# Key work two tiles ahead, and a rotation summed before its transpose, in a local-attention layer on eight cores

### Which function is being tuned?

```python
def _layer(x, wqkv, qs, ksc, wo, lg, lb, w1, b1, w2, b2):
    h = shift_token(x)
    q, k, v = jnp.split(h @ wqkv, 3, axis=-1)
    q, k, v = (to_heads(q), to_heads(k), to_heads(v))
    q = l2norm(q) * qs
    k = l2norm(k) * ksc
    q, k = rotary_xpos(q, k)          # q * cos * scale + rotate_half(q) * sin * scale; k the same, divided by scale
    o = local_attention(q, k, v)      # own window of 128 and the one before, causal
    x = x + o.transpose(0, 2, 1, 3).reshape(b, n, INNER) @ wo
    h = shift_token(x)
    h = (h - h.mean(-1)) / jnp.sqrt(h.var(-1) + 1e-05) * lg + lb
    a, g = jnp.split(h @ w1 + b1, 2, axis=-1)
    return x + (a * jax.nn.gelu(g, approximate=False)) @ w2 + b2
```

### What was edited?

The two parts of a rotation are added by one more operation, on VectorE for queries and the halo's keys, on POOL for the other keys, and the sum is transposed once. The keys of tile t+2 are projected, squared, summed and normalised in step t and rotated behind it; those of tile t+1 are transposed right after the scores of step t. The projections of values and queries (t+1) and keys (t+2) follow, all ahead of the transposes of the probabilities. The hidden tile's transpose moves one tile further ahead (t+3), the keys of tile 2 go to bank 3, which the second half of the scores of step 1 uses, and the weight splits of POOL come one step earlier. ScalarE and VectorE get new orders.

```diff
...
         def k_bank(t):
-            return ps[5] if t else ps[0]
+            return ps[{0: 0, 2: 3}.get(t, 5)]
...
                         tab[:, l, t:t + 1, 1, 1, a * 32:a * 32 + 32].to_broadcast((P, H, 32)), ALU.mult)
-                ins.then_inc(k_prod, 1)
+                ins.then_inc(k_turned, 1)
+                pool.wait_ge(k_turned, n + 1)
+                pool.tensor_tensor(rot[:, 1, 0, :], rot[:, 1, 0, :], rot[:, 1, 1, :], ALU.add).then_inc(k_prod, 1)
...
             for l in range(LAYERS):
-                for t in range(1, T):
-                    if t == T - 1:
+                if l:
+                    invert_k(l, 1)
+                rotate_keys(l, 1)
+                invert_q(l, 1)
+                invert_k(l, 2)
+                rotate_keys(l, 2)
+                if l:
+                    split_attn(l, (3,))
+                for t in range(1, T - 1):
+                    if t == T - 2:
                         group_rstd(l, 0)
-                    if t > 1 or l:
-                        invert_k(l, t)
-                    rotate_keys(l, t)
-                    invert_q(l, t)
-                    if l and t == 1:
-                        split_attn(l, (3,))
-                    if t in (2, 3):
-                        split_w1(l, 2 * t - 4, W1_PIECES)
-                        split_w1(l, 2 * t - 3, W1_PIECES)
-                    if t == 4:
+                    invert_q(l, t + 1)
+                    if t + 2 < T:
+                        invert_k(l, t + 2)
+                        rotate_keys(l, t + 2)
+                    if t in (1, 2):
+                        split_w1(l, 2 * t - 2, W1_PIECES)
+                        split_w1(l, 2 * t - 1, W1_PIECES)
+                    if t == 3:
                         split_w2(l)
...
                     copy_o(l, t - 1)
-                square_k(l, t + 1)
                 exps(l, t, 0)
+                round_k(l, t + 1)
                 exps(l, t, 1)
                 copy_v(l, t + 1)
+                square_q(l, t + 1)
                 copy_pT(l, t, 0)
+                if t + 2 < T:
+                    square_k(l, t + 2)
                 copy_pT(l, t, 1)
-                square_q(l, t + 1)
-                if t + 2 < T:
-                    copy_hT(l, t + 2)
                 round_q(l, t + 1)
-                round_k(l, t + 1)
+                if t + 3 < T:
+                    copy_hT(l, t + 3)
...
                 round_q(l, 1)
+                if l == 0:
+                    square_k(l, 2)
                 round_k(l, 1)
+                if l:
+                    square_k(l, 2)
+                copy_hT(l, 3)
                 for t in range(1, T - 1):
...
                 for hp in range(HP):
-                    for a in range(2):
-                        mm = pe.matmul(bank[:, hp * P:(hp + 1) * P], rot[:, i, a, hp * P:(hp + 1) * P],
-                                       ident[:, :], start=(a == 0), stop=(a == 1), is_transpose=True)
+                    mm = pe.transpose(bank[:, hp * P:(hp + 1) * P], rot[:, i, 0, hp * P:(hp + 1) * P], ident[:, :])
                 mm.then_inc(done, 1)
...
                 add_mask(l, t, 0)
-                add_mask(l, t, 1)
                 if t > 1:
+                    add_mask(l, t, 1)
                     pe.wait_ge(q_hi, q_before(l, t) + 1)
                     pe.wait_ge(q_lo, q_before(l, t) + 1)
                     spread_linv(l, t - 1)
                 score(l, t, 0)
+                if t == 1:
+                    pe.wait_ge(khat_ready, kv_before(l, 2) + 1)
+                    add_mask(l, t, 1)
                 score(l, t, 1)
             def step(l, t):
                 masks_and_scores(l, t)
+                transpose_k(l, t + 1)
+                if t + 2 < T:
+                    pe.wait_ge(hTlo_ready, kv_before(l, t + 2) + 1)
+                project_v(l, t + 1)
                 if t > 1:
                     pe.wait_ge(on_ready, q_before(l, t - 1) + 1)
                 project_q(l, t + 1)
-                project_v(l, t + 1)
+                if t + 2 < T:
+                    pe.wait_ge(k_lo, kv_before(l, t + 1) + 1)
+                    project_k(l, t + 2)
                 transpose_p(l, t, 0)
                 transpose_p(l, t, 1)
                 pe.wait_ge(v_ready, kv_before(l, t + 1) + 1)
                 if t > 1:
                     project_out(l, t - 1)
+                transpose_q(l, t + 1)
                 weigh(l, t, 0)
-                if t + 2 < T:
+                weigh(l, t, 1)
+                if t + 3 < T:
                     if t > 1:
-                        transpose_h(l, t + 2, x_attn, q_before(l, t))
+                        transpose_h(l, t + 3, x_attn, q_before(l, t))
                     else:
-                        transpose_h(l, t + 2, None, 0)
-                transpose_q(l, t + 1)
-                transpose_k(l, t + 1)
-                weigh(l, t, 1)
-                if t + 2 < T:
-                    pe.wait_ge(k_lo, kv_before(l, t + 1) + 1)
-                    project_k(l, t + 2)
+                        transpose_h(l, t + 3, None, 0)
...
             transpose_q(0, 1)
+            pe.wait_ge(v_ready, 2)
+            project_k(0, 2)
             transpose_k(0, 1)
-            pe.wait_ge(k_lo, kv_before(0, 1) + 1)
-            project_k(0, 2)
+            transpose_h(0, 3, hTlo_ready, 3)
             for l in range(LAYERS):
...
                 if more:
-                    pe.wait_ge(k_lo, kv_before(l + 1, 1) + 1)
+                    pe.wait_ge(hid_ready, (l + 1) * NG * NM)
                     project_k(l + 1, 2)
+                    transpose_h(l + 1, 3, v_ready, kv_before(l + 1, 1) + 1)
...
-            def rotate(l, t, i, src, done):
+            def rotate(l, t, i, src, n, turned, done):
...
                         tab[:, l, t:t + 1, i, 1, a * 32:a * 32 + 32].to_broadcast((P, H, 32)), ALU.mult)
-                ins.then_inc(done, 1)
+                ins.then_inc(turned, 1)
+                dve.wait_ge(turned, n + 1)
+                dve.tensor_tensor(rot[:, i, 0, :], rot[:, i, 0, :], rot[:, i, 1, :], ALU.add).then_inc(done, 1)
             def rotate_queries(l, t):
                 n = q_before(l, t)
                 dve.wait_ge(q_proj, n + 1)
                 dve.wait_ge(qT_ps, n)
-                rotate(l, t, 0, ps[4][:, :], q_prod)
+                rotate(l, t, 0, ps[4][:, :], n, q_turned, q_prod)
             def rotate_halo_keys():
                 dve.wait_ge(khat_ready, 1)
-                rotate(0, 0, 1, khat[:, :], k_prod)
+                rotate(0, 0, 1, khat[:, :], 0, k_turned, k_prod)
...
+                row_max(l, t, 0)
                 if t > 1:
                     normalise_o(l, t - 1)
-                sum_k(l, t + 1)
-                row_max(l, t, 0)
                 row_max(l, t, 1)
+                split_k(l, t + 1)
                 if t == T - 2:
                     tile_stats(l, 0, (0, 1))
                     group_var(l, 0)
+                rotate_queries(l, t + 1)
                 if t > 1:
                     split_oT(l, t - 1)
-                normalise_keys(l, t + 1)
-                rotate_queries(l, t + 1)
+                sum_q(l, t + 1)
+                if t + 2 < T:
+                    sum_k(l, t + 2)
                 if t > 1:
                     add_to_state(l, t - 1)
-                sum_q(l, t + 1)
                 if t == T - 2:
                     group_apply(l, 0)
-                if t + 2 < T:
-                    split_hT(l, t + 2)
                 invert_sums(l, t)
                 split_q(l, t + 1)
-                split_k(l, t + 1)
+                if t + 2 < T:
+                    normalise_keys(l, t + 2)
+                if t + 3 < T:
+                    split_hT(l, t + 3)
...
             split_q(0, 1)
+            sum_k(0, 2)
             split_k(0, 1)
+            normalise_keys(0, 2)
+            split_hT(0, 3)
             for l in range(LAYERS):
...
                     add_output(l, 5)
+                    sum_k(l + 1, 2)
+                    split_hT(l + 1, 3)
+                    normalise_keys(l + 1, 2)
...
```

More of the change, by code:

```diff
@@ L266, in program @@
         q_squared, q_summed, q_clipped, q_inverted = sems("q_squared q_summed q_clipped q_inverted")
-        q_prod, khat_ready, k_prod, qT_ps, kT_ps, q_hi, q_lo, k_hi, k_lo = sems(
-            "q_prod khat_ready k_prod qT_ps kT_ps q_hi q_lo k_hi k_lo")
+        q_turned, q_prod, khat_ready, k_turned, k_prod, qT_ps, kT_ps, q_hi, q_lo, k_hi, k_lo = sems(
+            "q_turned q_prod khat_ready k_turned k_prod qT_ps kT_ps q_hi q_lo k_hi k_lo")
         scored, maxed, bias_ready, exped, pT_ps, pTA_ready, pTB_ready, pv_done = sems(
```

### What did one profiled run look like?

The page is one execution under the profiler, slowest core; times in us unless marked ns, Lnnn a source line. Parts: engine busy times, 40 slices in busy tenths (PEclk is TensorE's granted clock), DMA queues, the critical chain, the costliest instruction groups (busy, mean ns, idle before and its releaser), DMA issues.

```text
span 327.0 us, 5451 instructions; the slowest of 8 cores (322.5 to 327.1 us)
## 1 busy us (share of the span) xinstructions
PE 273.6 (84%) x1944; PEld 225.8 (69%) x1944; DVE 206.5 (63%) x544; ACT 154.9 (47%) x359; POOL 164.0 (50%) x156
## 2 busy tenths in 40 slices
PE   0785778666979898978997999989898989897995
PEld 0554754555766777767886899867677767786995
DVE  2157687683647767678476845655757578577571
ACT  1465630441574748465924262383838384932220
POOL 2135732294267675764035348559493946024540
PEclk9998599595899999999998999999999999998999
DMA  6899400000000000005002000340000000000101
GB/s 154 215 313 318 133 4 0 0 1 3 1 0 2 10 0 10 0 9 195 11 8 64 2 0 3 93 165 0 11 0 0 10 1 10 2 9 8 34 0 49
DMA packets 9778, 15.12 MB, mean 46 GB/s; under 512 B 1470, under 2 KB 8267, under 8 KB 9752
## 3 DMA queue, kind: packets, MB, share of 16 engines
q1 hardware_dynamic: 9464, 14.62, 14.6%
q0 software_dynamic: 288, 0.16, 0.5%
HBM read 13.63 MB, written 0.66 MB: 44 GB/s over the span
## 4 chain that ended last, share of the span: by engine, by line
PE 43%; DVE 18%; ACT 15%; POOL 10%; issue 9%; DMA 4%; SPq 1%; POOLq 0%; ACTq 0%; DVEq 0%
PE ps L1058 11%; ACT probs L688 9%; PE ps L906 5%; PE ps L923 5%; PE ps L1068 4%; DMA xq<-x_seq 4%; PE ps L979 3%; PE ps L997 3%; POOL rn L471 3%; POOL w_lo L514 2%; PE ps L941 2%; POOL w_hi L509 2%; PE ps L964 2%; DVE ssum L1315 2%; DVE rowmax L1374 2%
## 5 line engine op out<-in xcount | busy, mean ns | idle before, releaser
L688 ACT ACTIVATE probs<-ps,negmax,rn 128x256 f32<-128x256 f32 x80 | 43.9, 568 | 32.0 <-DVE negmax L1378 32.0
L906 PE MATMUL ps<-attn_hi_sb,xT 128*128 128x512 f32 x128 | 47.0, 425 | 3.7 <-DVE kL L1365 3.7
L471 POOL TENSOR_TENSOR rn<-ssum,minus_half 128x8 f32<-128x8 f32 x21 | 35.2, 1674 | 24.6 <-DVE ssum L1319 24.2
L540 POOL TENSOR_TENSOR hidl<-hid,hidh 114x256 fp32r<-114x256 f32 (+3 forms) x24 | 21.2, 883 | 48.8 <-DVE hidh L1475 48.8
L906 PEld LDWEIGHTS ps<-attn_hi_sb,xT 128*128 128x128 f32 x128 | 25.4, 199 | 12.0 <-DVE kL L1365 5.6
L964 PE MATMUL ps<-ident,probs 128*128 128x128 f32 x160 | 24.1, 281 | 9.9 <-ACT probs L688 9.8
L1058 PE MATMUL ps<-hnTh,w_hi 128*114 128x256 f32 (+3 forms) x96 | 30.8, 320 | 0.6 <-DVE hnTl L1462 0.6
L1058 PE MATMUL ps<-hnTl,w_hi 128*114 128x256 f32 (+3 forms) x96 | 29.7, 309 | 0.0
L1058 PE MATMUL ps<-hnTh,w_lo 128*114 128x256 f32 (+3 forms) x96 | 29.7, 309 | 0.0
L964 PEld LDWEIGHTS ps<-ident,probs 128*128 128x128 f32 x160 | 17.5, 140 | 16.6 <-ACT probs L688 15.5
L1374 DVE TENSOR_REDUCE rowmax<-ps 128x2 f32<-128x512 f32 x40 | 27.3, 682 | 1.7 <-PE ps L954 1.7
(11 more groups left out here) (162 smaller groups left out, 711.9 us busy)
## 6 DMA issues: line engine op xcount, KB each, us to landing
attn_w<-wqkv SPq DMA_DIRECT2D x2, 1536.0 KB, 15.9
w_flat<-w SPq DMA_DIRECT2D x2, 1364.0 KB
w_in<-w SPq DMA_DIRECT2D x2, 570.0 KB
xq<-x_seq SPq DMA_DIRECT2D x2, 512.0 KB, 8.9
attn_w<-wo SPq DMA_DIRECT2D x2, 512.0 KB, 9.5
rows<-rows SPq DMA_DIRECT2D x1, 769.0 KB
xw<-xw SPq DMA_DIRECT2D x1, 768.0 KB, 9.3
state<-x_own SPq DMA_DIRECT2D x1, 768.0 KB, 18.6
```

Source lines behind the costliest of these rows:

```text
L471: pool.tensor_tensor(rn[:, t % 2, c], ssum[:, c], minus_half[:, 0:H], ALU.pow).then_inc(inverted, 1)
L540: pool.tensor_tensor(hidl[0:MW[m], m, 0:width], hid[0:MW[m], m, 0:width], f32(hidh[0:MW[m], m, 0:width]), ALU.subtract).then_inc(hid_lo, 1)
L688: act.activation(probs[:, a, i, :], ps[2 * a + i // 2][:, (i % 2) * D:(i % 2 + 1) * D], ACT.Exp, scale=rn[:, t % 2, H + h:H + h + 1], bias ...
L906: mm = pe.matmul(bank[:, :], xT[:, a, c, at:at + P], wqkv_s[b][:, c, i * INNER:(i + 1) * INNER], start=(c == n == 0), stop=(c == DC - 1 an ...
```

### How fast was the old version?

| what | value |
|---|---|
| median of 3 runs | 329.82 us (329.26 to 339.33) |
| the profiled execution | 329.5 us; span 327.0 us |
| busy share of the span: PE, DVE, ACT, POOL | 84%, 63%, 47%, 50% |
| one step (109 to 126 us): PE, DVE, ACT, POOL busy | 15.67, 11.34, 10.17, 11.83 us |
| the same step: value and query projections on PE | 119.17 to 122.05 us |
| the same step: key projection on PE | 114.63 to 116.15 us |
| the same step: rotation of queries on DVE | 678 ns, then 2 of 412 ns |
| the same step: keys normalised on DVE | 683 ns |
| the same step: squares of queries on ACT, sum on DVE | 670 ns; 682 and 340 ns |

### Did it help?

New time over old: 1.071, so slower.

The change made the kernel slower: 357.38 us (354.78 to 359.86, 4 runs) against 334.04 us (329.26 to 339.33, 4 runs) of the kernel before; the ratio is 1.071 with a 95% interval of 1.057 to 1.086, from executions of 350.83 to 354.78 us (3) against 329.26 and 329.82 us. Some executions show a lower granted clock on part of the cores and take longer, as all seven of the kernel before did beside the first four experiments (335.71 to 338.93 us), so for these four the text goes by the spans of the dies (medians of four cores) in which no core did: 324.3 us for the kernel before, 346.0 us for the changed one. The profiled execution took 354.78 us; its slowest core spans 353.0 us, and the medians of the two dies are 345.8 and 346.0 us, where they were 324.4 and 325.0.

What follows compares the result with a forecast made beforehand. The prediction took a ring through POOL, about 15.6 us a step, to bound the middle attention steps, above TensorE's 14.2. Sum: 329.8 - 8.5 (layer 1) - 2 (layer 2) = 319.3 us; predicted 319 us, range 311 to 326.

Steps and rivals of the forecast that it cites:

- The failed step: Attention steps of both layers: middle steps fall from 17.0 to about 15.6 us, saving 8.5 us in layer 1, 2 in layer 2.
- Row maxima ahead of the key sums: Attention steps: with four pieces of TensorE work under the exponentials, this should end the waits, some 1.5 us.
- TensorE's own limit: Steady attention steps: with transposes halved and waits gone, TensorE alone would allow about 14.2 us a step.
- The start of a layer: First attention steps: 3 us saved in layer 1; in layer 2 about 3.5 us lost, 5 to 6 won later.
- The ring through POOL: Attention steps: key transpose, projections, query work, squares, powers, key normalising, rotation and sum, 15.3 us, some 15.6 with hand-overs.
- The sums: Rotations in the attention steps: POOL's added sum costs about 1.3 us; halving the rotated tiles' transposes frees about 0.9 us.
- The rival: Every attention step: POOL late with keys, TensorE waits for it, both layer starts pay: 333 us; slower by over 2%, 0.05.

Runs made afterwards that it cites:

- the first four experiments: POOL's weight splits cut in the changed kernel (343.67 us) and in the kernel before (336.57 us); the new order alone (345.45 us); the sums alone (342.82 us).

### Why was the prediction wrong?

Measured: the kernel went from about 330 us to about 353 us, a ratio of 1.071, where 319 us were forecast. Steps are told for one core, the same in every profile, which lost 20.1 us from the scores of the first step to those of the last; a die's span is the median of its four cores.

**Main cause.** VectorE's operations with two SBUF inputs, and its casts and scalar operations from SBUF, stand still while POOL multiplies, adds or subtracts in SBUF, and the change lays the two onto each other. The two-column product that makes the negated row maxima took 0.16 us in all 40 instances before and 0.69 us in the mean after, up to 2.82 us, which ended with POOL's 2.92 us weight split. With POOL's splits of the feed-forward weights cut to one column each, step 4 of layer 2 fell from 21.8 to 17.9 us and step 3 from 16.6 to 15.6, and the median span of a die from 346.0 to 336.8 us, 9.2 of the 21.7 us that the change had cost; the same cut in the kernel before moved it from 324.3 to 324.0. The rest of the loss is told below: the start of a layer, the added sums, TensorE's clock behind its waits. When the splits were held back until the maxima were done, with all work kept, the product was back at 0.16 us in the median, but cast and subtraction of the attention output went from 0.42 and 0.69 us to 1.54 and 2.00 us, and the ratio was 1.081. By the Trainium skill, "SBUF — State Buffer", section "Who interferes with whom", the two engines share a port pair as an exclusive lock: a VectorE operation with two SBUF inputs, or a copy or cast in a mode of two ports, contends with a GpSimd operation that reads SBUF, and the one that starts first blocks the other. Beside POOL's products, sums and splits the trace agrees, down to the common end at 289.5 us; beside its powers it doesn't, as the product took 0.16 us while a power ran for 1.64 us.

**The failed step.** The prediction took every duration from the old order and laid it into the new one, and so subtracted 8.5 us for layer 1 and 2 us for layer 2, which lost 8.1 and 11.0 us instead. "Row maxima ahead of the key sums" was to end the waits for exponentials, at no price on VectorE. In the old order the maxima fell where POOL was idle or in a power; nothing in the sum asked what POOL does at the new place. Step 4, for which at most 15.6 us were forecast, and less if the last steps reached TensorE's own limit, took 21.6 and 21.8 us (16.3 before); part of that is TensorE's clock, granted at 0.50 for some 2 us behind its waits.

**The start of a layer.** I said the maximum of layer 2's first step would slip by 2.7 us and the step cost 3.5 us: the mechanism held, the size was 5.2 us (15.8 to 21.0). For layer 1 I counted 3 us won ahead of the first scores and nothing lost; the first scores came 1.9 us earlier on this core and 0.6 us in the mean of all eight, and the step behind them was 2.5 us longer. With the sum and the power of tile 2's keys off the chain the first steps took 16.0 and 17.9 us, against 18.8 and 21.0 us: 5.9 us, of which longer steps 4 and a longer part between took back all but 1.5 on this core; the kernel took 347.6 us.

**The ring through POOL.** Right in kind, short in size. I had 15.6 us for a turn; from one key transpose to the next it took 17.15 us (92.75 to 109.90 us). This is one turn in the chain that ended last, slowest core of the kernel after (start, length, what):

```profile
92.75 1.01 PE ps L936 x4
93.77 4.03 PE ps L920 x12
97.80 0.02 issue
97.82 0.69 DVE rot L1349
98.51 0.67 DVE rot L1354 x2
...
99.21 0.70 DVE rot L1359
...
99.99 0.61 ACT sq L673
...
101.60 1.45 POOL rn L471
...
103.21 1.83 POOL rn L471
...
105.07 0.70 DVE khat L1375
...
105.84 1.30 POOL rot L485
107.14 1.37 POOL rot L490 x2
...
108.58 1.28 POOL rot L495
109.85 0.04 issue
109.90 1.07 PE ps L936 x4
```

The mis-sized terms are TensorE's. I had 0.5 us for the transposes and 2.9 us for value and query projections; they took 1.0 and 4.0 us, together 1.6 us more, which is the whole difference. TensorE had waited 2.4 us for POOL ahead of the next turn, and then ran at half the clock (windows of the slowest core after: window, length, busy time of PE, PEld, DVE, ACT and POOL, granted clock, DMA share, GB/s):

```profile
106.00:110.00 4.00, 1.57 (x25) 1.37 (x24) 3.20 (x8) 2.07 (x7) 3.92 (x5) 1.00 0.00 0
110.00:113.00 3.00, 3.00 (x10) 2.52 (x11) 2.97 (x4) 2.02 (x8) 2.92 (x3) 0.50 0.00 0
113.00:116.00 3.00, 3.00 (x14) 2.40 (x13) 1.50 (x4) 1.60 (x5) 2.80 (x2) 0.93 0.00 0
```

0.50 is the lower of its two levels, 1.2 of 2.4 GHz. In the turn shown the clock was 0.50 too, from 94 to 96 us, behind a wait of 2.5 us. Before, the clock in these steps was 1.00. So a wait of TensorE in the ring lengthened the ring's own TensorE part.

**The sums.** The prediction priced POOL's added sum at 1.3 us in the ring (1.28 measured) and at nothing elsewhere. With the sums alone in the old order the dies took 335.4 us against 324.3, and step 4 of layer 2 19.9 us against 16.3: VectorE's clip of the query sums, 0.17 us elsewhere, took 1.20 us beside POOL's new sum. The other 2.6 us of that step weren't taken apart.

**What was right, and didn't pay.** Eight transposes a step were saved, and the idle time ahead of the probabilities' transposes fell from 9.9 to 4.2 us. But the saved time lay on an engine that now waits 24.1 us ahead of the rotated tiles and 9.3 us ahead of the output projection, so none of it reached the end.

**The rival.** The sentence for the other side named POOL, late with the keys in every step, and 333 us. It had the direction and the engine; it lacked the stop of VectorE, and fell some 20 us short in size. It had been given 0.05.

**What stays open.** Without the splits step 4 is still 1.6 us longer than before; TensorE waits up to 1.6 us there for the split of the attention output, which the new order puts behind the query rotation, but that order wasn't tried by itself. Some 4 us of the steps' loss come only with the new order and the added sums together. With the sums alone the first scores came 3.7 us later (mean of eight cores), for a reason that no run shows. The cut splits and the shorter start weren't tried in one kernel, so how much both leave is open. In layer 1 the wait of the second half of the first scores for tile 2's keys wasn't tried by itself.

### What carries over to other kernels?

Before an order is changed, lay VectorE's small SBUF-to-SBUF operations against POOL's long ones at the new places; two columns cost up to 2.82 us here beside a POOL operation of 2.92, and moving the POOL work only moved the stop, as VectorE had no wait left to take it. Row maxima and other operations with a PSUM input kept their time (0.68 us), so they are the ones to put beside POOL. A loop that is closed through POOL should be priced with TensorE at the clock it will have after its wait, not at the clock of the old, busy order.

### What did the runs show of the hardware that I had not expected?

Not all of POOL's operations stop VectorE. In the kernel before, a power of 8 columns ran for 1.64 us, and the product for the maxima beside it took 0.16 us, while the clip of the key sums had just been held by a weight split (0.88 us instead of 0.17, to 102.49 us, with the split's end at 102.46). Timeline of the slowest core before, POOL and then VectorE:

```profile
100.80 1.66 POOL L502 TENSOR_TENSOR w_lo<-w_flat,w_hi 128x682 fp32r<-128x682 f32 x1
102.56 1.64 POOL L471 TENSOR_TENSOR rn<-ssum,minus_half 128x8 f32<-128x8 f32 x1
...
101.61 0.88 DVE L1319 TENSOR_SCALAR ssum<-ssum 128x8 f32<-128x8 f32 x1
102.40 0.68 DVE L1374 TENSOR_REDUCE rowmax<-ps 128x2 f32<-128x512 f32 x1
103.11 0.16 DVE L1378 TENSOR_TENSOR negmax<-rowmax,rn 128x2 f32<-128x2 f32 x1
```

So the sign of the cause stood in the trace of before, in one line in which an operation of 0.17 us took 0.88 us.
